# Four plain copies of a fused attention, retention and feed-forward kernel go from VectorE to ScalarE

### Which function is being tuned?

```python
q = heads(layernorm(x) @ Wq); k = heads(ctx @ Wk); v = heads(ctx @ Wv)      # 16 heads of 16
x = x + merge(softmax(q @ k.T * scale + mask) @ v) @ Wo                     # cross attention
n = layernorm(x); x_ = n / rms(n) * rms_w
q, k, v, ff = split(x_ @ w_qkvff.T)                                         # retention
y = groupnorm((xpos(q) @ xpos(k).T * decay) @ v) * gn_w + gn_b
y = (silu(n @ w_gated.T + b_gated) * y) @ w_proj.T + b_proj
x = x + n + gelu(ff) @ w_ff.T + y
h = gelu(layernorm(x) @ ternary(W1).T + b1)                                 # feed-forward
x = x + layernorm(x) + h @ ternary(W2).T + b2
```

### What was edited?

Four plain copies are issued by ScalarE and no longer by VectorE: `qk_t` (128 x 512 from PSUM, slot 0), `o_t` (128 x 256 from PSUM, slot 8), and the two halves of `h_hi` (128 x 512 f32 to f16 each), which now stand right behind their four gelus in slots 18 and 19. On VectorE they stood in slots 19 and 0 of the step. The plans of TensorE and GpSimd stay as they are.

```diff
-ACT_PLAN = {6: [("y_squares", 2), ("XT", -1)], 7: [("Q", -1)], 10: [("squares_sum", 1)],
+ACT_PLAN = {0: [("T2", 2)], 6: [("y_squares", 2), ("XT", -1)], 7: [("Q", -1)], 8: [("OT", 1)], 10: [("squares_sum", 1)],
             12: [("T", 1)], 16: [("G", 1), ("T3", 2)], 17: [("VR", 1), ("FF", 1)], 18: [("Ha", 2)],
             19: [("Hb", 2)]}
-DVE_PLAN = {0: [("Hb", 3), ("T2", 2)], 3: [("O2", 3), ("q_stats", -1)], 4: [("ST", 2)], 5: [("q_norm", -1), ("Y", 2)],
-            6: [("y_variance", 2)], 7: [("Q", -1)], 8: [("OT", 1)], 9: [("WO", 1), ("y_norm", 2)], 10: [("norm", 1), ("YT", 2), ("rms_norm", 1)],
+DVE_PLAN = {3: [("O2", 3), ("q_stats", -1)], 4: [("ST", 2)], 5: [("q_norm", -1), ("Y", 2)],
+            6: [("y_variance", 2)], 7: [("Q", -1)], 9: [("WO", 1), ("y_norm", 2)], 10: [("norm", 1), ("YT", 2), ("rms_norm", 1)],
             11: [("ACC", 2)], 12: [("T", 1), ("ffn_norm", 2)],
-            14: [("QK", 1)], 15: [("G", 1)], 16: [("T3", 2)], 17: [("gate", 1)], 19: [("Ha", 2)]}
+            14: [("QK", 1)], 15: [("G", 1)], 16: [("T3", 2)], 17: [("gate", 1)]}
...
+            def T2(u):                                          # ScalarE
+                act.wait_ge(sem("t2_done"), u + 1)
+                need(act, sem("st_done"), u)
+                need(act, sem("rbd_ready"), u)
+                copy(qk_t[:, :, :], r1[:, :].rearrange("p (k n) -> p k n", k=4)).then_inc(sem("qk_t_ready"), 1)
+
+            def OT(u):
+                act.wait_ge(sem("ot_done"), u + 1)
+                need(act, sem("wo_done"), u)
+                copy(o_t[:, :, :, :], r1[:, 0:C].rearrange("p (b h r) -> p h b r", b=TB, h=2)
+                     ).then_inc(sem("ot_ready"), 1)
...
                 for m in range(4):
                     nc.scalar.activation(h_g[:, first + m, :], bank[:, P * m:P * m + P], ACT.Gelu,
                                          bias=b1[:, first + m:first + m + 1]).then_inc(sem("h_g_ready"), 1)
+                act.wait_ge(sem("h_g_ready"), 8 * u + first + 4)
+                if first == 0:
+                    need(act, sem("o2_done"), u)
+                copy(h_hi[:, first:first + 4, :], h_g[:, first:first + 4, :]).then_inc(sem("h_hi_ready"), 1)
...
-            def OT(u):                                          # VectorE
-                dve.wait_ge(sem("ot_done"), u + 1)
-                need(dve, sem("wo_done"), u)
-                v.tensor_copy(o_t[:, :, :, :], r1[:, 0:C].rearrange("p (b h r) -> p h b r", b=TB, h=2)
-                              ).then_inc(sem("ot_ready"), 1)
...
-            def high_hidden(u, half):
-                dve.wait_ge(sem("h_g_ready"), 8 * u + 4 * half + 4)
-                if half == 0:
-                    need(dve, sem("o2_done"), u)
-                part = slice(4 * half, 4 * half + 4)
-                v.tensor_copy(h_hi[:, part, :], h_g[:, part, :]).then_inc(sem("h_hi_ready"), 1)
...
-            def T2(u):
-                dve.wait_ge(sem("t2_done"), u + 1)
-                need(dve, sem("st_done"), u)
-                need(dve, sem("rbd_ready"), u)
-                v.tensor_copy(qk_t[:, :, :], r1[:, :].rearrange("p (k n) -> p k n", k=4)).then_inc(sem("qk_t_ready"), 1)
```

More of the change, by code:

```diff
@@ L989, in _ @@
             context_high(0, 1)
-            stages = {"T3": T3, "XT": XT, "squares_sum": squares_sum, "Q": Q, "Ha": Ha, "Hb": Hb, "T": TR,
+            stages = {"T2": T2, "OT": OT, "T3": T3, "XT": XT, "squares_sum": squares_sum, "Q": Q, "Ha": Ha, "Hb": Hb, "T": TR,
                       "G": GA, "VR": VR,
@@ L1342, in _ @@
             v.tensor_copy(ident16[:, :], ident[:, :]).then_inc(sem("ident16_ready"), 1)
-            stages = {"Q": Q, "OT": OT, "WO": WO, "T3": T3, "norm": norm, "rms_norm": rms_norm,
-                      "Ha": Ha, "Hb": Hb, "T": TR, "T2": T2, "G": GA,
+            stages = {"Q": Q, "WO": WO, "T3": T3, "norm": norm, "rms_norm": rms_norm,
+                      "T": TR, "G": GA,
                       "QK": QK, "gate": gate_out, "O2": O2, "q_stats": q_stats_, "q_norm": q_norm, "ST": ST, "Y": Y,
```

### What did one profiled run look like?

One profiled execution on the slowest core, in us unless ns is written; L12 is line 12 of the kernel. 1 busy time (PEld: TensorE's weight loads), 2 busy tenths in 40 slices (PEclk: granted clock), 3 DMA queues, 4 the chain that ended last, 5 costly groups with the idle time before them and its releaser, 6 DMA issues.

```text
span 428.8 us, 12436 instructions
## 1 busy us (share of the span) xinstructions
PE 345.6 (81%) x4084; PEld 270.2 (63%) x4084; DVE 307.8 (72%) x918; ACT 230.7 (54%) x602; POOL 214.6 (50%) x366
## 2 busy tenths in 40 slices
PE   2988779878898889898989898989898887575545
PEld 1656557656676777676767676867676666354424
DVE  2347997887889698969896988698969894543421
ACT  2248747548554955495558555855586558013102
POOL 2040393446275637564755475556554546336432
PEclk9969889989899999999999999999999999679967
DMA  6297491112111211121112111211100000000000
GB/s 175 71 316 177 101 207 35 33 32 57 33 32 33 57 33 34 44 57 31 31 43 55 31 31 43 55 31 31 43 19 15 14 2 2 14 0 2 15 0 13
DMA packets 41734, 21.90 MB, mean 51 GB/s; under 512 B 21376, under 2 KB 40800, under 8 KB 41696
## 3 DMA queue, kind: packets, MB, share of 16 engines
q1 hardware_dynamic: 41392, 21.15, 19.3%
q10 hardware_dynamic: 304, 0.26, 0.2%
HBM read 20.30 MB, written 1.10 MB: 50 GB/s over the span
## 4 chain that ended last, share of the span: by engine, by line
PE 31%; DVE 20%; issue 19%; ACT 18%; POOL 9%; DMA 1%; DVEq 1%; ACTq 1%; POOLq 1%; SPq 0%
ACT w_n L907 4%; DVE o_raw L1091 3%; ACT prob L871 3%; DVE k_lo L1037 3%; ACT p_hi L847 3%; ACT L871 2%; PE p_kv L492 2%; PE p_pt L523 2%; POOL qbd_hi L1431 2%; DVE p_lo L1037 1%; PE p_r L704 1%; POOL qbd_lo L1431 1%; PE p_r L628 1%; DVE st L1209 1%; PE p_r L714 1%
## 5 line engine op out<-in xcount | busy, mean ns | idle before, releaser
L871 ACT ACTIVATE prob<-sm,neg_max 128x257 f32<-128x257 f32 x128 | 63.8, 506 | 0.1
L1037 DVE SCALAR_TENSOR_TENSOR p_lo<-p_pt,p_hi 128x512 f16<-128x512 f32 x64 | 44.0, 688 | 22.0 <-ACT p_hi L847 21.6
L847 ACT ACTIVATE p_hi<-p_pt 128x512 f16<-128x512 f32 x64 | 38.1, 595 | 35.4 <-PE p_pt L523 35.3
L1069 DVE CUSTOM_DVE_ANT_0 sm<-p_s,mask_b 128x257 f32<-128x257 f32 x128 | 48.9, 420 | 0.8 <-PE p_s L510 0.5
L523 PE MATMUL p_pt<-ident,prob 128*128 128x128 f32 x256 | 39.7, 278 | 1.4 <-DVE p_lo L1037 1.1
L847 ACT ACTIVATE v_s<-p_kv 128x512 f16<-128x512 f32 x32 | 19.3, 602 | 27.9 <-PE p_kv L496 27.9
L540 PE MATMUL p_o<-v_s,p_hi 128*128 128x64 f16 x256 | 30.5, 197 | 1.4 <-DVE p_lo L1037 1.2
L523 PEld LDWEIGHTS p_pt<-ident,prob 128*128 128x128 f32 x256 | 28.7, 142 | 3.7 <-issue 2.1
L541 PE MATMUL p_o<-v_s,p_hi 128*128 128x64 f16 x256 | 30.2, 196 | 0.0
L542 PE MATMUL p_o<-v_s,p_lo 128*128 128x64 f16 x256 | 30.2, 196 | 0.0
L1415 POOL TENSOR_TENSOR o_sum<-o_raw,last_pv 128x128 f32<-128x128 f32 x16 | 7.3, 455 | 45.5 <-DVE o_raw L1091 36.0
(11 more groups left out here) (222 smaller groups left out, 1212.0 us busy)
## 6 DMA issues: line engine op xcount, KB each, us to landing
ctx_s<-in_ctx SPq DMA_DIRECT2D x32, 192.0 KB, 2.8
mask_b<-mask_dram SPq DMA_DIRECT2D x32, 64.2 KB, 3.1
ctx_s<-in_ctx SPq DMA_DIRECT2D x32, 64.0 KB, 2.8
w_n<-in_w SPq DMA_DIRECT2D x2, 1024.0 KB, 9.2
qkvff_n<-in_qkvff SPq DMA_DIRECT2D x1, 1280.0 KB, 6.2
xq<-in_x SPq DMA_DIRECT2D x8, 128.0 KB, 2.8
xr<-in_x SPq DMA_DIRECT2D x8, 128.0 KB, 3.0
out<-y_out SPq DMA_DIRECT2D x8, 128.0 KB, 2.7
```

Source lines behind the costliest of these rows:

```text
L847: return nc.scalar.activation(o, i, ACT.Copy, scale=scale)
L871: nc.scalar.activation(prob[:, par, g, :], sm[:, g, :], ACT.Exp, bias=neg_max[:, g:g + 1], scale=-1.0, accum_out=sums[:, b, g:g + 1]).then ...
L1037: return v.scalar_tensor_tensor(out=o, in0=x, scalar=scale, in1=high, op0=ALU.mult, op1=ALU.subtract)
L1069: v.tensor_tensor_reduce(sm[:, g, :], p_s[half][:, 0:M], mask_b[:, b, :], -(HD ** -0.5), HUGE, ALU.add, ALU.min, neg_max[:, g:g + 1]).then ...
```

### How fast was the old version?

| what | value |
|---|---|
| median of three runs | 429.17 us (429.14 to 429.73) |
| the profiled execution's own time | 430.6 us |
| its span in the profile | 428.8 us |
| TensorE (PE) busy | 345.6 us, 81% |
| VectorE (DVE) busy | 307.8 us, 72% |
| ScalarE (ACT) busy | 230.7 us, 54% |
| GpSimd (POOL) busy | 214.6 us, 50% |
| chain that ended last, by engine | PE 31%, DVE 20%, issue 19%, ACT 18%, POOL 9% |

### Faster or slower?

New time over old: 1.042, so slower.

The changed kernel took 447.35 us (median of four, 446.47 to 448.33) against 429.31 us before, a ratio of 1.042 with a 95% interval of 1.040 to 1.044: 18.0 us slower. The profiled execution's span is 445.5 us (428.8 before).

What follows compares the result with a forecast made beforehand. ScalarE was taken to bound the gelu stretch, VectorE the next; 2.1 us in each of six steps (12.6) and about 1 in the drain, on 429.2, gave about 442.8 us. Predicted: 442.5, between 437 and 447; slower 0.90.

Steps and rivals of the forecast that it cites:

- the mechanism forecast for the steps: ScalarE limits the gelu stretch; its added 1.8 us per step delays p_lo and the VectorE stretch that follows.
- gelu copies, in a step: Two copies in ScalarE's gelu stretch: about 0.65 us each, including a wait until the last gelu has ended.
- transposed queries and keys, in a step: Copy in ScalarE's gelu stretch: about 0.5 us, from two 512-column copies there starting 0.48 us apart.
- attention output, in a step: Copy ahead of the values' high part on ScalarE: moves VectorE's v_s from 208.0 to about 208.6; 0.3 us of loss.
- a regular step in all: Each of six steps holding all four copies alongside attention: 2.1 us longer, 12.6 us together.
- from the seventh tile's sum of squares to the end: Forecast of 2.1 us for a full step and about 1 us for the drain.
- ScalarE is the limit in the stretch of the gelus: From 228.8 to 238.6 us ScalarE is busy 9.74 of 9.80; VectorE's saved 0.68 us copy there buys nothing.
- the drain costs about 1 us: In the drain each moved copy sits on a serial chain; about 1 us in all.
- TensorE starts later behind the transposed keys: TensorE's next products need the transposed keys, so they start later too; no separate size given.

### Why the time was slower, and where the prediction fell short

Slower was right, and so, in the main, was the mechanism forecast for the steps; the time, 447.35 us, lies just above the range of 437 to 447 given around 442.5. The size went wrong in the drain, by the path that came to run over TensorE there and by its clock, and in one step, by the clock.

The main cause of the 18.0 us is a queue. ScalarE was already busy for 9.74 of 9.80 us in the stretch of a step with the gelus, the table loads and the exponentials, and the change puts three more copies there, 1.8 us. VectorE's next subtraction, which needs a high part that ScalarE copies behind them, then starts that much later: its wait went from 0.36 to 3.27 us, and a regular step from 43.45 to 45.30 us, in five steps of the trace 9.6 of the 10.9 us that they grew by. VectorE's busy time fell by 17.3 us and none of that shortened the kernel. The second part of the cause lies behind the same queue: the copy of the transposed queries and keys now stands behind a table load and two exponentials, TensorE waits for it ahead of the second feed-forward product, 1.83 us in a step (0.89 before) and 4.04 us in the drain (1.37 before), and at times runs on at half pace. With this one copy put back on VectorE the first part of the drain, up to the eighth tile's sum of squares, took 38.94 us instead of 42.55; with matmuls without use in the wait and the copy left on ScalarE it took 39.59.

Step by step:

| term | forecast, us | measured, us |
|---|---|---|
| gelu copies, in a step | 1.3 | 1.36 (43.45 to 44.81 with these alone moved) |
| transposed queries and keys, in a step | 0.5 | 0.49 (44.81 to 45.30) |
| attention output, in a step | 0.3 | 0.0 (44.81 with this copy on either engine, the gelu copies on ScalarE) |
| a regular step in all | 2.1 | 1.85 (43.45 to 45.30) |
| one step with a fall of the clock | none | 1.3 more (46.62 instead of 45.30) |
| from the seventh tile's sum of squares to the end: the sixth full step and the drain | 2.1 + 1 | 6.0 (86.6 to 92.7) |

- That ScalarE is the limit in the stretch of the gelus, so that VectorE's savings there buy nothing: right, and the prices of those copies were right within 0.1 us.
- That the attention output's copy delays the high part of the attention's values and so costs 0.3 us: half right. In the changed kernel the high part did start behind the copy (211.46 behind 211.18 us), and with the copy on ScalarE VectorE's subtraction for the values started 0.66 us later in the step than with it on VectorE (0.6 forecast), but the step didn't grow. An operation of VectorE a little further on, the retention output's normalization, took 0.51 instead of 0.89 us and ended 0.28 us after a product of GpSimd both times, so the delay was gone behind it.
- That the drain costs about 1 us: this is the step that failed. The term stood for the copies on a serial chain of the drain, without a row for its size, and it left out what hangs on the copy of the transposed queries and keys. In the kernel before TensorE waited 1.37 us for that copy and ran the 16 products behind it 0.11 us apart, beside the chain that ended last. Now it waited 4.04 us, the products lie on that chain, and they run 0.21 us apart, 3.59 us in all. The half pace went on behind them; with matmuls without use in the wait the same part of the drain was 3.0 us shorter. The term makes 2.9 us of the miss of 4.9 (6.0 against 3.1 in the table). Of the 6.0 us 3.7 came back when this copy alone was put back on VectorE; the other 2.3 came with the gelu copies.
- That TensorE starts later behind the transposed keys was said, and its clock left out. With matmuls without use in that wait, all four copies still on ScalarE, the kernel took 440.89 us instead of 447.35, and the undisturbed steps did not change.

The moves don't add up one by one. The gelu copies alone cost 9.6 us (439.05 against 429.46 in the same session), the transposed queries and keys alone 3.1 (432.55), the attention output 0.3 (439.32 against 439.05): 13.0 us. All together cost 18.0. The missing 5 us appear when the transposed copy has to queue on ScalarE behind the gelu copies; putting that one copy back on VectorE, which stood idle at the time, returned 8.0 us. In the traces 2.6 of that lie in five steps, 3.6 in the drain and 1.4 in the first 125 us, which vary anyway. The moved transposed copy alone can bring the half pace about too: one of five executions with only this copy moved took 439.11 us instead of 432.55, and 12 of its 16 products in the drain ran at half pace.

Two levels of the clock are seen in the distance of the products of 256 columns: 0.11 us at a granted clock of 1.00 and 0.21 us at 0.50. The page "TensorE: Matmul & The Clock Gate" of the Trainium skill, section "Wait — 56ns, not 53.3ns?", gives N columns over 1.2 GHz for the lower level and N over 2.4 GHz plus 2.5 ns for the upper; for 256 columns that is an estimate of 213 and 109 ns, and the trace agrees.

The choice of copies was not a good one either. On VectorE the gelu copies, f32 to f16 within SBUF, took 0.43 us for 512 columns, where nothing disturbed them, and its copy of as many columns out of PSUM took 0.68. On ScalarE they take 0.63 and 0.57. So the gelu copies went to the slower engine for them. The page "VectorE: DVE Perf Modes" of the Trainium skill, section "The perf-mode tier table", has VectorE copy f32 from SBUF at twice the plain rate. Its section "Why PSUM operands drop a tier" leaves f32 from PSUM at the plain rate. The two durations agree with that order.

What stays open: how often the clock falls in a regular step, and why in that one. It did in one step of five in the trace of the changed kernel. It also did in one step (46.24 and 46.19 us) of the two runs that kept the transposed copy on VectorE and moved the gelu copies, behind waits of less than 1 us, so that the 1.3 us of that one step are not shown to be owed to the transposed copy. One trace for each kernel gives no rate. Some 2 us in the first 125 us differ between traces as well: the stretch between the first two sums of squares took 41.4 to 42.4 us at a granted clock of 0.92 in three traces, the kernel before and the changed one among them, and 39.8 to 40.1 us at 0.96 in three others. Matmuls without use were not put into the kernel before, whose drain has half pace of its own (a granted clock of 0.84 and 0.85 in its two parts). So the share of the clock, some 5 to 6.5 us of the 18, is known to a microsecond or two.

### What carries over to other kernels?

Balance engines by the stretch, not by the total: ScalarE had 46% of the span free, and 0.06 of 9.80 us where three of these copies went. Before a copy moves, look at what stands ahead of it in the new queue (here a table load and two exponentials) and at who waits for it; if that is TensorE, price its wait with the half pace that can follow it, above all in the drain, where nothing else fills it. When several moves land in one stretch, price them together.

### What did the runs show of the hardware that was not expected?

- The clock fell behind 1.83 us of waiting in one step of five, with 14 matmuls of that step at half pace (0.21 us apart), while the other four steps, with waits of 1.71 to 1.93 us, kept it at 1.00. In the drain 4.04 us of waiting went ahead of the half pace, and further on 2.12 us, where the kernel before kept full pace behind 1.86. With the transposed copy back on VectorE one step fell behind waits of 0.83 and 0.95 us. So in these traces the length of one wait does not tell whether the clock falls.
- Useless matmuls paid: 28 of them in the wait of each of five steps and 60 and 18 in the two waits of the drain took 6.5 us off the changed kernel, 440.89 instead of 447.35.
- The normalization of the retention output, an operation of VectorE with two inputs in SBUF, took 0.89 or 0.51 us by when it started, and ended 0.28 us after GpSimd's product both times. In the changed kernel, where it started only 0.10 us before that product ended, it took 0.43 us, and in the drain of the kernel before 0.42 us. The page "SBUF — State Buffer" of the Trainium skill, section "Who interferes with whom", says that such an instruction contends with one of GpSimd that reads SBUF. The traces agree; no run isolated it.
